# Value matmuls one step later in four attention stages, and rounded halves of rotated queries and keys made by ScalarE

## The chip, the cores and the metric

One core of one Trainium2 chip runs the whole program in one launch. The metric is the device time of one execution in microseconds (us). The kernel is written engine by engine: TensorE (PE), VectorE (DVE), ScalarE (ACT), GpSimd (POOL) and SyncE (SP, which issues the large transfers) each run their own list of instructions, and semaphores order them. Each engine takes its list in the order in which it is written.

## The reference, cut to what matters

The program is two decoder layers on 64 sequences of 128 tokens with 128 features. Each layer is a self-attention, a cross-attention (77 context rows) and a mixture of experts, each behind a layer norm and with a residual. The change touches the attentions alone:

```python
x = x + _L0_attn_ref(_layernorm(x), ...)             # A0: self
x = x + _L0_xattn_ref(_layernorm(x), ctx, ctx, ...)  # A1: cross
x = x + _L0_ffn_ref(_layernorm(x), ...)              # M0: experts
x = x + _L1_attn_ref(_layernorm(x), ...)             # A2: self, rotary, causal
x = x + _L1_xattn_ref(_layernorm(x), ctx, ctx, ...)  # A3: cross, relative bias
x = x + _L1_ffn_ref(_layernorm(x), ...)              # M1: experts

# one attention, 16 heads of 8 features
scores = einsum('bhtd,bhsd->bhts', q, k) * scale     # A2: causal mask; A3: + bias
attn = softmax(scores); out = einsum('bhts,bhsd->bhtd', attn, v)
```

In A2 the queries and keys are rotated first (`t * cos + rot * sin`).

## The kernel before

`program` runs A0, A1, M0, A2, A3, M1 one after the other. All four attentions are the function `attention`, with switches: `cross`, `biased`, `rope` and `causal` (both A2 alone), `rel` (A3 alone).

An attention is a software pipeline of steps k. Every step handles one half batch n (8 of the 16 heads of one sequence; 128 half batches). Every eighth step also starts a new group of four sequences: layer norm, transposition, projections to q, k and v, and the spreading of q and k through DRAM into `q_parts` and `k_parts`. The constants `T_AT`, `Q_AT`, `K_AT`, `V_AT`, `LS` say in which step each part stands; the loop body holds 16 steps. In what follows a step is named by its k modulo 8. Ahead of the change, with n counted from step k:

- Step k, PE: scores of n = k-20 with queries on the partitions (`ps_s`, L525; in A2 the mask is put there first, L511). They may only overwrite `ps_s` when DVE has taken the row maxima of the half batch before (`row_max_free`).
- Step k, DVE: row maxima of n = k-20 (L425).
- Step k, PE: the transposed scores of n = k-21 (`ps_st`, L544), and minus the row maxima added to them (L552). In A3 the L544 matmuls wait until DVE and ACT have put the bias there (L167, L164).
- Step k, ACT: exponential of n = k-21 from `ps_st` into `probs` (L366), two instructions.
- Step k, POOL, A2 alone: the part above the diagonal of `probs` for n = k-22 is set to zero (L300, called the select below), two instructions. Its semaphore, `kept_done`, is what the value matmuls of A2 wait for; in the other stages it is the exponential's.
- Step k, PE, last in the step: value matmuls of n = k-22 into `ps_o` (L630), 16 of them.
- Every second step: DVE turns `ps_o` over, takes reciprocals, normalizes and turns again (L409, L431, L434, L444; called the output group below); PE multiplies by `wo` a step later (L615); ACT copies that to `proj`; POOL adds it to `x` (L348).

PE's other work within a step stands between L552 and L615: the transposition of `h` in step 2 (L567), queries in step 3 (L578, L579), keys in step 4 (L590, L591), values in step 7 (L603). In A2 DVE multiplies by cosine and sine (L456, L458); POOL then adds the two products (L326), rounds to 16 bit (L332, the high half) and takes the remainder (L334, the low half). This is POOL's block for the queries in step 4 and for the keys in step 5. SP writes both halves to DRAM and reads them back spread out.

`probs` has four tiles of 512 columns: two half batches. The exponential of n waits until the value matmuls of n-2 are done.

Of the kernel before, what the change touches and what calls it, by code (L numbers as in the profile page):

```python
# [14 lines left out]
ACT = mybir.ActivationFunctionType  # L15
# [3 lines left out]
P = 128  # L19
# [7 lines left out]
NG = B // GB  # L27
# [10 lines left out]
T_AT, Q_AT, K_AT, V_AT = 10, 11, 12, 15  # L38
# [45 lines left out]
def attention(nc, c, name, w, ahead, spread, *, nk, scale, biased, rope, causal, rel, x_dram, ctx_dram):  # L84
# [9 lines left out]
    n_bodies = -(-(NP + LS + 7) // BODY)  # L94

    with ExitStack() as stack:
# [20 lines left out]
        probs = sb("probs", [P, 4, 512])  # L117
# [102 lines left out]
        with nc.Block() as block:  # L220
# [64 lines left out]
            def _(pool):  # L285
# [5 lines left out]
                def body(i):  # L291
                    for k in range(BODY):

                        off = k - LS - 2
                        if causal and valid(n := place(i, off, 1), NP):
                            for u in range(2):
                                pool.wait_ge(exp_done, 2 * n + u + 1)
                                pool.sem_inc(kept_from, 1)
                                both = probs[:, 2 * (off % 2) + u, :].rearrange("p (g t) -> p g t", g=4)
                                nc.gpsimd.affine_select(both, both, [[0, 4], [1, P]], ALU.is_ge, 0.0, base=0,  # L300
                                                        channel_multiplier=-1).then_inc(kept_done, 1)
# [16 lines left out]
                        for at, roped, part, whole, done, cut, hi, lo, stored, n_col in (  # L318
                            (Q_AT + 1, q_rope1, 0, q_all, q_done, q_cut, q_cut_hi, q_cut_lo, q_stored, GB * P),
                            (K_AT + 1, k_rope1, 1, k_all, k_done, k_cut, k_cut_hi, k_cut_lo, k_stored, cols),  # L320
                        ):
                            off = k - at
                            if off % 8 == 0 and valid(q := place(i, off, 8), NG):
                                if rope:
                                    pool.wait_ge(roped, 2 * q + 2)
                                    nc.gpsimd.tensor_tensor(whole[:], whole[:], rope_b[:, part], ALU.add).then_inc(done, 1)  # L326
                                pool.wait_ge(done, q + 1)
                                if not isinstance(q, int) or q >= 1:

                                    pool.wait_ge(stored, 64 * q)  # L330
                                pool.sem_inc(cut_from, 1)
                                nc.gpsimd.tensor_copy(cut[:, 0, :], whole[:, 0:n_col]).then_inc(hi, 1)  # L332
                                pool.wait_ge(hi, q + 1)
                                nc.gpsimd.tensor_tensor(cut[:, 1, :], whole[:, 0:n_col], cut[:, 0, :], ALU.subtract).then_inc(lo, 1)  # L334

                        off = k - LS - 4
# [5 lines left out]
                        off = k - LS - 6  # L342
# [11 lines left out]
            def _(act):  # L354
                def body(i):
                    for k in range(BODY):
# [3 lines left out]
                        for u in range(2):  # L360
                            if valid(n, NP):
                                act.wait_ge(st_made, 2 * n + u + 1)
                                if u == 0 and (not isinstance(n, int) or n >= 2):

                                    act.wait_ge(pv_made, n - 1)
                                nc.scalar.activation(probs[0:nk, 2 * (off % 2) + u, :], ps_st[0:nk, u, :], ACT.Exp,  # L366
# [4 lines left out]
                        off = k - LS - 5  # L371
# [7 lines left out]
                        if not rope and off % 8 == 0 and valid(q := place(i, off, 8), NG):  # L379
                            take_q(act, act_eng, q)  # L380
                        off = k - K_AT
# [9 lines left out]
            def _(dve):  # L391
# [6 lines left out]
                def body(i):  # L398
# [3 lines left out]
                    for k in range(BODY):  # L402

                        off = k - LS - 4
# [84 lines left out]
            def _(pe):  # L489
# [9 lines left out]
                def body(i):  # L499
                    for k in range(BODY):  # L500
# [106 lines left out]
                        off = k - LS - 5  # L607
# [9 lines left out]
                        off = k - LS - 2  # L617
                        if valid(n := place(i, off, 1), NP):
# [6 lines left out]
                            for u in range(2):  # L625
                                pe.wait_ge(probs_done, 2 * n + u + 1)
                                for g in range(4):
# [4 lines left out]
                                             probs[0:nk, 2 * t + u, g * P:(g + 1) * P].rearrange("p (b t) -> p b t", t=32),  # L632
# [1247 lines left out]
```

## Time and profile before

| | |
|---|---|
| median of 3 runs | 2452.28 us (2443.05 to 2462.63) |
| the profiled execution, its own time | 2448.92 us |
| its span, first to last instruction | 2447.1 us |
| mean granted TensorE clock | 0.859 of 2.4 GHz |
| busy: PE, DVE, ACT, POOL | 77%, 67%, 44%, 52% of the span |

The rows below are of the profiled execution, with times from the start of its span. Busy time is an average over stages with different limits, so the stages are read apart. The four attentions fill about 30 to 325 us (A0), 350 to 640 (A1), 1360 to 1790 (A2) and 1835 to 2228 (A3).

### The profile page before, as it was taken

What the parts mean: (1) busy time and instruction counts of PE and PEld (TensorE: products, weight loads), DVE (VectorE), ACT (ScalarE), POOL (GpSimd) and SP (SyncE); (2) the same over time, 40 slices, a digit from 0 to 9 for tenths busy, and PEclk for the clock granted to TensorE, in tenths of its full rate; (3) what the DMA queues carried; (4) which work ended last, traced back from release to release, by engine and by line L of the source; (5) the groups of instructions that cost most, each with busy time, mean ns of one, the idle gap of its engine ahead of it and who ended that gap; (6) DMA issues with size and microseconds to landing.
All of it is one profiled execution on the core that took longest, in us unless ns stands there. A gap on an engine that the chain in (4) does not pass through costs nothing. (4 is left out here: it accounts for less than half of the span.)

```text
span 2447.1 us, 73739 instructions
## 1 busy us (share of the span) xinstructions
PE 1890.6 (77%) x26676; PEld 1284.3 (52%) x26676; DVE 1636.2 (67%) x4308; ACT 1073.6 (44%) x2119; POOL 1275.1 (52%) x1517
## 2 busy tenths in 40 slices
PE   5888969999779558776773789899848988885543
PEld 3666647777667435444442455455525665564532
DVE  4888847777767667555452577677737887875752
ACT  3666636666434225444441343334415665662121
POOL 4555535555226248888885677777733333321133
PEclk8999979999769669888886899999968998996556
DMA  5323323333211024433334322221213222223224
GB/s 168 122 103 115 127 82 99 106 104 103 74 39 42 27 68 79 80 67 68 66 54 88 104 71 71 84 86 69 70 48 93 69 87 64 75 71 105 56 69 104
DMA packets 207871, 200.38 MB, mean 82 GB/s; under 512 B 38331, under 2 KB 179771, under 8 KB 207675
## 3 DMA queue, kind: packets, MB, share of 16 engines
q1 hardware_dynamic: 182395, 178.62, 23.6%
q0 software_dynamic: 25344, 20.01, 5.7%
q8 instruction: 83, 1.36, 0.2%
q14 instruction: 49, 0.40, 0.1%
HBM read 110.83 MB, written 91.92 MB: 83 GB/s over the span
## 5 line engine op out<-in xcount | busy, mean ns | idle before, releaser
L366 ACT ACTIVATE A_probs<-A_ps_st 128x512 f32<-128x512 f32 (+1 forms) x1024 | 553.2, 591 | 564.5 <-PE A_ps_st L552 564.5
L425 DVE TENSOR_REDUCE A_row_max<-A_ps_s 128x4 bf16<-128x512 f32 (+1 forms) x1024 | 555.8, 564 | 177.3 <-PE A_ps_s L525 131.7
L630 PE MATMUL A_ps_o<-A_probs,A_v_ones 128*32 128x128 f32 (+1 forms) x8192 | 345.2, 285 | 31.3 <-POOL A_probs L300 29.5
L552 PE MATMUL A_ps_st<-minus_identb,A_row_max 128*128 128x128 bf16 (+1 forms) x4096 | 337.8, 228 | 0.0
L552 PEld LDWEIGHTS A_ps_st<-minus_identb,A_row_max 128*128 128x128 bf16 (+1 forms) x4096 | 251.1, 110 | 50.9 <-issue 5.4
L1446 POOL DMA_INDIRECT acc<-M_experts_res,M_index x144 | 228.5, 1587 | 79.4 <-issue 42.6
L630 PEld LDWEIGHTS A_ps_o<-A_probs,A_v_ones 128*32 128x32 f32 (+1 forms) x8192 | 195.4, 111 | 130.3 <-POOL A_probs L300 35.8
L1431 POOL DMA_INDIRECT M_experts_rows<-table,M_index x144 | 168.3, 1169 | 160.6 <-issue 152.8
L544 PE MATMUL A_ps_st<-A_q_parts,A_k_parts 32*128 32x128 f16 (+1 forms) x4096 | 215.0, 225 | 42.4 <-DVE A_ps_st L167 22.6
L525 PE MATMUL A_ps_s<-A_k_parts,A_q_parts 32*128 32x128 f16 (+1 forms) x4096 | 187.3, 212 | 36.9 <-DVE A_row_max L425 31.1
L525 PEld LDWEIGHTS A_ps_s<-A_k_parts,A_q_parts 32*128 32x128 f16 x4096 | 107.8, 95 | 194.3 <-issue 119.2
L300 POOL TENSOR_SCALAR_AFFINE_SELECT A_probs<-A_probs 128x512 f32<-128x512 f32 x256 | 157.7, 640 | 73.2 <-ACT A_probs L366 73.1
L348 POOL TENSOR_TENSOR x<-x,A_proj 128x128 f32 (+1 forms) x256 | 117.2, 458 | 144.1 <-ACT A_proj L164 98.2
L409 DVE STREAM_TRANSPOSE A_turned<-A_ps_o 128x256 f32<-128x256 f32 x256 | 111.8, 437 | 91.7 <-PE A_ps_o L630 87.8
L332 POOL CAST A_q_cut<-A_q_all 128x512 f16<-128x512 f32 x64 | 39.0, 609 | 241.9 <-ACT A_q_all L162 142.5
L544 PEld LDWEIGHTS A_ps_st<-A_q_parts,A_k_parts 32*128 32x128 f16 (+1 forms) x4096 | 130.4, 105 | 56.5 <-DVE A_ps_st L167 40.1
L307 POOL TENSOR_TENSOR A_rstd<-A_var_eps,minus_half 128x4 f32<-128x4 f32 x64 | 65.2, 1018 | 178.5 <-DVE A_var_eps L483 178.3
L1474 ACT ACTIVATE M_experts_act_g<-M_experts_ps_g 128x512 f32<-128x512 f32 x128 | 76.4, 597 | 139.5 <-PE M_experts_ps_u L1647 139.5
L434 DVE TENSOR_TENSOR A_normed<-A_turned,A_recip 128x128 f32<-128x128 f32 x256 | 132.5, 518 | 0.3
L1551 DVE TENSOR_TENSOR M_experts_hid<-M_experts_act_g,M_experts_ps_u 128x512 f32<-128x512 f32 x128 | 88.0, 688 | 60.6 <-ACT M_experts_act_g L1474 57.3
L1623 PE MATMUL M_experts_ps_d<-M_experts_out_hi,M_experts_hid_hi 128*128 128x128 f16 x576 | 123.0, 247 | 1.6 <-DVE M_experts_res L1537 1.6
L1624 PE MATMUL M_experts_ps_d<-M_experts_out_lo,M_experts_hid_hi 128*128 128x128 f16 x576 | 122.2, 246 | 0.0
(221 smaller groups left out, 4051.5 us busy)
## 6 DMA issues: line engine op xcount, KB each, us to landing
spread_q<-A_q_cut SPq DMA_DIRECT2D x256, 128.0 KB, 1.8
A_q_parts<-spread_q SPq DMA_DIRECT2D x64, 512.0 KB, 4.1
spread_k<-A_k_cut SPq DMA_DIRECT2D x128, 128.0 KB, 1.8
A_k_parts<-spread_k SPq DMA_DIRECT2D x32, 512.0 KB, 4.6
spread_k<-A_k_cut SPq DMA_DIRECT2D x128, 77.0 KB, 2.3
A_k_parts<-spread_k SPq DMA_DIRECT2D x32, 308.0 KB, 4.0
table<-M_h SPq DMA_DIRECT2D x32, 256.0 KB, 2.4
A_cT<-in_ctxT SPq DMA_DIRECT2D x32, 154.0 KB, 2.9
```

Of the source, the lines that this page charges most:

```text
L300: nc.gpsimd.affine_select(both, both, [[0, 4], [1, P]], ALU.is_ge, 0.0, base=0, channel_multiplier=-1).then_inc(kept_done, 1)
L366: nc.scalar.activation(probs[0:nk, 2 * (off % 2) + u, :], ps_st[0:nk, u, :], ACT.Exp, scale=scale).then_inc(exp_done, 1)
L425: nc.vector.tensor_reduce(row_max[:, 2 * (off % 2) + u, :], ps_s[:, u, 0:4 * nk].rearrange("p (g k) -> p g k", g=4), AX.X, ALU.max).then_i ...
L434: nc.vector.tensor_tensor(normed[:].rearrange("p (m e v) -> p m e v", m=8, e=2), turned[:, :, 0:18].rearrange("p m (e v) -> p m e v", e=2) ...
L525: ins = mm(ps_s[:, u, g * nk:(g + 1) * nk], q_parts[at, par, g, r * P:(r + 1) * P], k_parts[at, par, g, r * nk:(r + 1) * nk], start=fresh, ...
L544: mm(ps_st[0:nk, u, g * P:(g + 1) * P], k_parts[at, par, g, r * nk:(r + 1) * nk], q_parts[at, par, g, r * P:(r + 1) * P], start=g == 0 and ...
L552: ins = mm(ps_st[0:nk, u, g * P:(g + 1) * P], row_max[:, jj + u, g:g + 1].to_broadcast([P, nk]), c.minus_identb[:], start=False, stop=g == ...
L630: ins = mm(into[:, :, t, :], v_ones[0:nk, par, H * r + 4 * (2 * t + u) + g, from_:from_ + VW], probs[0:nk, 2 * t + u, g * P:(g + 1) * P].r ...
L1431: nc.gpsimd.indirect_dma_start(out=rows[:, e % 2, t, :], out_offset=None, in_=table, in_offset=bass.IndirectOffsetOnAxis(ap=index[:, e, t: ...
L1446: nc.gpsimd.indirect_dma_start(out=acc, out_offset=bass.IndirectOffsetOnAxis(ap=index[:, e, hh * nh + t:hh * nh + t + 1], axis=0), in_=res ...
L1623: mm(to, hi, out_hi[:, par, ch, :], start=ch == 0, stop=False)
L1624: mm(to, hi, out_lo[:, par, ch, :], start=False, stop=False)
```

## The change

The value matmuls move one step later, from n = k-22 to n = k-23 in step k. All that follows them moves with them: the output group, the projection by `wo`, its copy, the bias and the addition to `x`. So the output group goes from the even steps to the odd ones, and the projection by `wo` from the odd to the even ones. `probs` gets eight tiles, and the exponential of n now waits for the value matmuls of n-4. The projection to values (`V_AT`) moves from step 7 to step 0. The exponential and the select stay where they were. In A2 the high halves of queries and keys are now made by ScalarE, each in the same step as POOL's block, behind that step's exponentials and the copy of `proj`; POOL goes on to the low half when ScalarE is done.

```diff
-T_AT, Q_AT, K_AT, V_AT = 10, 11, 12, 15
+T_AT, Q_AT, K_AT, V_AT = 10, 11, 12, 16
-        probs = sb("probs", [P, 4, 512])
+        probs = sb("probs", [P, 8, 512])
...
                                 pool.sem_inc(cut_from, 1)
-                                nc.gpsimd.tensor_copy(cut[:, 0, :], whole[:, 0:n_col]).then_inc(hi, 1)
+                                if not rope:
+                                    nc.gpsimd.tensor_copy(cut[:, 0, :], whole[:, 0:n_col]).then_inc(hi, 1)
                                 pool.wait_ge(hi, q + 1)
...
-        off = k - LS - 6       # POOL, x + proj
+        off = k - LS - 7
...
-                                if u == 0 and (not isinstance(n, int) or n >= 2):
-                                    act.wait_ge(pv_made, n - 1)
+                                if u == 0 and (not isinstance(n, int) or n >= 4):
+                                    act.wait_ge(pv_made, n - 3)
...
-                        off = k - LS - 5       # ACT, copy to proj
+                        off = k - LS - 6
...
+                            off = k - at        # at = Q_AT + 1, K_AT + 1
+                            if rope and off % 8 == 0 and valid(q := place(i, off, 8), NG):
+                                act.wait_ge(done, q + 1)
+                                if not isinstance(q, int) or q >= 1:
+                                    act.wait_ge(stored, 64 * q)
+                                nc.scalar.activation(cut[:, 0, :], whole[:], ACT.Copy).then_inc(hi, 1)
...
-                        off = k - LS - 4       # DVE, output group
+                        off = k - LS - 5
...
-                        off = k - LS - 5       # PE, projection by wo
+                        off = k - LS - 6
...
-                        off = k - LS - 2       # PE, value matmuls
+                        off = k - LS - 3
```

What this does to the lists is seen in the part of A2 that is written out ahead of its loop. ScalarE before, steps 2 to 6 (`x2` is one half batch):

```order
L164 ACTIVATE A_proj<-A_ps_c 128x128
L366 ACTIVATE A_probs<-A_ps_st 128x512 x2
L164 ACTIVATE A_hT<-A_ps_a 128x512
L366 ACTIVATE A_probs<-A_ps_st 128x512 x2
L164 ACTIVATE A_proj<-A_ps_c 128x128
L366 ACTIVATE A_probs<-A_ps_st 128x512 x4
L164 ACTIVATE A_proj<-A_ps_c 128x128
```

ScalarE now, the same steps:

```order
L164 ACTIVATE A_proj<-A_ps_c 128x128
L164 ACTIVATE A_hT<-A_ps_a 128x512
L367 ACTIVATE A_probs<-A_ps_st 128x512 x4
L164 ACTIVATE A_proj<-A_ps_c 128x128
L392 ACTIVATE A_q_cut<-A_q_all 128x512
L367 ACTIVATE A_probs<-A_ps_st 128x512 x2
L392 ACTIVATE A_k_cut<-A_k_all 128x512
L367 ACTIVATE A_probs<-A_ps_st 128x512 x2
L164 ACTIVATE A_proj<-A_ps_c 128x128
```

The queries' high half stands behind the copy of step 4's projection, and the keys' high half stands ahead of the exponentials of step 6. GpSimd before, steps 3 to 7 (the select is L300):

```order
L300 AFFINE_SELECT A_probs<-A_probs 128x512 x4
L326 TENSOR_TENSOR A_q_all<-A_q_all,A_rope_b 128x512
L332 CAST A_q_cut<-A_q_all 128x512
L334 TENSOR_TENSOR A_q_cut<-A_q_all,A_q_cut 128x512
L348 TENSOR_TENSOR x<-x,A_proj 128x128
L300 AFFINE_SELECT A_probs<-A_probs 128x512 x2
L326 TENSOR_TENSOR A_k_all<-A_k_all,A_rope_b 128x512
L332 CAST A_k_cut<-A_k_all 128x512
L334 TENSOR_TENSOR A_k_cut<-A_k_all,A_k_cut 128x512
L300 AFFINE_SELECT A_probs<-A_probs 128x512 x2
```

GpSimd now, steps 4 to 7:

```order
L300 AFFINE_SELECT A_probs<-A_probs 128x512 x2
L326 TENSOR_TENSOR A_q_all<-A_q_all,A_rope_b 128x512
L335 TENSOR_TENSOR A_q_cut<-A_q_all,A_q_cut 128x512
L300 AFFINE_SELECT A_probs<-A_probs 128x512 x2
L326 TENSOR_TENSOR A_k_all<-A_k_all,A_rope_b 128x512
L335 TENSOR_TENSOR A_k_cut<-A_k_all,A_k_cut 128x512
L349 TENSOR_TENSOR x<-x,A_proj 128x128
L300 AFFINE_SELECT A_probs<-A_probs 128x512 x4
```

The two casts are gone from the list, and the select of step 6 still stands behind the whole block for the keys, with an addition to `x` now ahead of it. TensorE before, end of step 4 and step 5:

```order
L590 MATMUL A_ps_a<-A_hT,A_wk_rot 128x512
L591 MATMUL A_ps_a<-A_hT,A_wk 128x512
L630 MATMUL A_ps_o<-A_probs,A_v_ones 32x4x32 x8
L511 MATMUL A_ps_s<-A_maskb,minus_identb 128x512 x2
L525 MATMUL A_ps_s<-A_k_parts,A_q_parts 128x128 x8
L544 MATMUL A_ps_st<-A_q_parts,A_k_parts 128x128 x8
L552 MATMUL A_ps_st<-minus_identb,A_row_max 128x128 x8
L615 MATMUL A_ps_c<-A_wo,A_outT 128x128
```

TensorE now, the same place:

```order
L602 MATMUL A_ps_a<-A_hT,A_wk_rot 128x512
L603 MATMUL A_ps_a<-A_hT,A_wk 128x512
L627 MATMUL A_ps_c<-A_wo,A_outT 128x128
L642 MATMUL A_ps_o<-A_probs,A_v_ones 32x4x32 x8
L523 MATMUL A_ps_s<-A_maskb,minus_identb 128x512 x2
L537 MATMUL A_ps_s<-A_k_parts,A_q_parts 128x128 x8
L556 MATMUL A_ps_st<-A_q_parts,A_k_parts 128x128 x8
L564 MATMUL A_ps_st<-minus_identb,A_row_max 128x128 x8
```

The projection by `wo` went from step 5 into step 4, behind the keys; the value matmuls stand at the same place of a step but belong to the half batch before.

## Rows read from the trace of the kernel before

**Rows 1.** Busy time by stretch: window, length, engines (count), TensorE clock, DMA, GB/s.
```profile
1360.00:1790.00 430.00, 381.48 (x5800) 219.23 (x5798) 304.51 (x695) 168.26 (x350) 316.25 (x452) 0.94 0.22 75
1835.00:2228.00 393.00, 351.54 (x5738) 235.38 (x5737) 307.40 (x789) 241.05 (x476) 116.44 (x165) 0.92 0.24 72
```

**Rows 2.** Page: value matmuls, idle before them; waits 1340 to 1840 us: total, times, longest.
```profile
L630 PE MATMUL A_ps_o<-A_probs,A_v_ones 128*32 128x128 f32 (+1 forms) x8192 | 345.2, 285 | 31.3 <-POOL A_probs L300 29.5
...
PE A_ps_o L630 <- POOL A_probs L300: 29.5, 37, 2.0
```

**Rows 3.** Timeline of TensorE in A2, one period: start, length, line, count, [idle before].
```profile
1500.72 0.61 PE L511 MATMUL A_ps_s<-A_maskb,minus_identb 128*128 128x512 bf16 x2
...
1503.30 0.60 PE L511 MATMUL A_ps_s<-A_maskb,minus_identb 128*128 128x512 bf16 x2 [0.22 <-DVE A_row_max L425]
...
1504.19 0.62 PE L552 MATMUL A_ps_st<-minus_identb,A_row_max 128*128 128x128 bf16 x8
1506.53 0.43 PE L630 MATMUL A_ps_o<-A_probs,A_v_ones 128*32 128x128 f32 x8 [1.72 <-POOL A_probs L300]
...
1507.71 1.03 PE L511 MATMUL A_ps_s<-A_maskb,minus_identb 128*128 128x512 bf16 x2
...
1509.24 1.03 PE L552 MATMUL A_ps_st<-minus_identb,A_row_max 128*128 128x128 bf16 x8
1510.07 1.24 PE L603 MATMUL A_ps_a<-A_wv,A_hT 128*128 128x128 f32 x8
1511.14 0.39 PE L615 MATMUL A_ps_c<-A_wo,A_outT 128*128 128x128 f32 x2
...
1512.04 0.61 PE L511 MATMUL A_ps_s<-A_maskb,minus_identb 128*128 128x512 bf16 x2
...
1514.58 0.61 PE L511 MATMUL A_ps_s<-A_maskb,minus_identb 128*128 128x512 bf16 x2 [0.46 <-DVE A_row_max L425]
...
1517.63 0.61 PE L511 MATMUL A_ps_s<-A_maskb,minus_identb 128*128 128x512 bf16 x2 [0.21 <-DVE A_row_max L425]
...
1520.15 0.60 PE L511 MATMUL A_ps_s<-A_maskb,minus_identb 128*128 128x512 bf16 x2
...
1524.16 0.61 PE L511 MATMUL A_ps_s<-A_maskb,minus_identb 128*128 128x512 bf16 x2
...
1527.96 0.39 PE L511 MATMUL A_ps_s<-A_maskb,minus_identb 128*128 128x512 bf16 x1
```

**Rows 4.** Timeline of GpSimd in A2, steps 5 and 6.
```profile
1501.34 1.22 POOL L300 TENSOR_SCALAR_AFFINE_SELECT A_probs<-A_probs 128x512 f32<-128x512 f32 x2
1502.53 1.27 POOL L326 TENSOR_TENSOR A_k_all<-A_k_all,A_rope_b 128x512 f32<-128x512 f32 x1
1503.99 0.61 POOL L332 CAST A_k_cut<-A_k_all 128x512 f16<-128x512 f32 x1 [0.19 <-POOL A_k_all L326]
1504.68 1.15 POOL L334 TENSOR_TENSOR A_k_cut<-A_k_all,A_k_cut 128x512 f16<-128x512 f32 x1
1505.79 1.27 POOL L300 TENSOR_SCALAR_AFFINE_SELECT A_probs<-A_probs 128x512 f32<-128x512 f32 x2
1507.04 0.45 POOL L348 TENSOR_TENSOR x<-x,A_proj 128x128 f32 x1
```

**Rows 5.** Timeline of ScalarE in A2, steps 5, 6 and 7.
```profile
1502.05 1.08 ACT L366 ACTIVATE A_probs<-A_ps_st 128x512 f32<-128x512 f32 x2 [2.71 <-PE A_ps_st L552]
...
1504.63 1.08 ACT L366 ACTIVATE A_probs<-A_ps_st 128x512 f32<-128x512 f32 x2 [1.33 <-PE A_ps_st L552]
...
1511.57 0.28 ACT L164 ACTIVATE A_proj<-A_ps_c 128x128 f32<-128x128 f32 x1 [0.59 <-PE A_ps_c L615]
```

**Rows 6.** Busy time and TensorE clock behind that wait, columns as in rows 1.
```profile
1506.90:1510.30 3.40, 3.24 (x39) 1.77 (x36) 0.88 (x2) 0.41 (x1) 1.76 (x4) 0.50 0.66 213
```

**Rows 7.** Waits, 1835 to 2228 us (A3): of VectorE, and of TensorE.
```profile
DVE A_row_max L425 <- DVE A_stats L475: 9.8, 38, 1.0
...
PE A_ps_st L544 <- DVE A_ps_st L167: 22.6, 26, 1.3
```

More of the change, by code:

```diff
@@ L93, in attention @@
     cols = GB * nk
-    n_bodies = -(-(NP + LS + 7) // BODY)
+    n_bodies = -(-(NP + LS + 8) // BODY)
     with ExitStack() as stack:
@@ L298, in body @@
                                 pool.sem_inc(kept_from, 1)
-                                both = probs[:, 2 * (off % 2) + u, :].rearrange("p (g t) -> p g t", g=4)
+                                both = probs[:, 2 * (off % 4) + u, :].rearrange("p (g t) -> p g t", g=4)
                                 nc.gpsimd.affine_select(both, both, [[0, 4], [1, P]], ALU.is_ge, 0.0, base=0,
@@ L362, in body @@
                                 act.wait_ge(st_made, 2 * n + u + 1)
-                                if u == 0 and (not isinstance(n, int) or n >= 2):
-                                    act.wait_ge(pv_made, n - 1)
-                                nc.scalar.activation(probs[0:nk, 2 * (off % 2) + u, :], ps_st[0:nk, u, :], ACT.Exp,
+                                if u == 0 and (not isinstance(n, int) or n >= 4):
+                                    act.wait_ge(pv_made, n - 3)
+                                nc.scalar.activation(probs[0:nk, 2 * (off % 4) + u, :], ps_st[0:nk, u, :], ACT.Exp,
                                                      scale=scale).then_inc(exp_done, 1)
@@ L380, in body @@
                             take_q(act, act_eng, q)
+                        for at, whole, done, cut, hi, stored in (
+                            (Q_AT + 1, q_all, q_done, q_cut, q_cut_hi, q_stored),
+                            (K_AT + 1, k_all, k_done, k_cut, k_cut_hi, k_stored),
+                        ):
+                            off = k - at
[4 more added lines that the diff above has]
+                                nc.scalar.activation(cut[:, 0, :], whole[:], ACT.Copy).then_inc(hi, 1)
                         off = k - K_AT
@@ L402, in body @@
                     for k in range(BODY):
-                        off = k - LS - 4
+                        off = k - LS - 5
                         b = place(i, off, 2)
@@ L631, in body @@
                                              v_ones[0:nk, par, H * r + 4 * (2 * t + u) + g, from_:from_ + VW],
[L632 removed]
+                                             probs[0:nk, 2 * (off % 4) + u, g * P:(g + 1) * P].rearrange("p (b t) -> p b t", t=32),
                                              start=u == 0, stop=u == 1,
```

## The prediction

> **What bounds the kernel now.** I read the busy time by stretch first. It sets A2 apart: 430 us of the span of 2447 us, with a TensorE clock of 0.94, and GpSimd busy for 316 us of them, against 116 us of 393 in A3 [rows 1]. Then the page's groups and the waits: of 31.3 us that TensorE stands idle ahead of value matmuls in the whole program, 29.5 us are waits for the select on GpSimd, and the waits list of A2's surroundings has all of them, 37 times, up to 2.0 us [rows 2]. A0, A1 and A3 hardly lose anything there: taking the value matmuls later can pay in A2 alone.
>
> Then the timeline, one period of eight steps [rows 3]. The L511 rows are the starts of steps 5, 6, 7, 0, 1, 2, 3, 4, 5, so the steps last 2.58, 4.41, 4.33, 2.54, 3.05, 2.52, 4.01 and 3.80 us, 27.24 in all. Steps 3 and 4 are long because of the queries and keys. Step 6 is long because its value matmuls wait 1.72 us. GpSimd's rows say why [rows 4]: the select of step 6 starts at 1505.79, though its exponentials had ended at 1502.05 + 1.08 = 1503.13 [rows 5]; between them stands the block for the keys, 1502.53 to about 1505.8. Step 7 has no such wait and still lasts 4.33 us: TensorE's clock is 0.94 over the stage [rows 1], but 0.50 in the stretch behind the wait [rows 6], that is 1.2 instead of 2.4 GHz. The mask pair, 0.54 from its start to the next row's at 1503.84 in step 6, is listed with 1.03 instead of 0.60 [rows 3].
>
> Without the wait step 6 would last about 2.54, as step 0 does, which also has the output group on VectorE: 1.87 less. Step 7 at the full clock is 0.89 to the end of the scores (1503.30 to 1504.19), 0.42 of L552 (half of 1509.24 to 1510.07, which ran at 0.50), 1.07 of values and 0.90 of L615 with the value matmuls (1510.07, 1511.14, 1512.04): 3.28, or 1.05 less. So the late select costs **2.9 us a period**. Sixteen groups make sixteen blocks for keys, but the first is over before there are half batches to select: 15 periods.
>
> **The change, part by part.**
>
> *Value matmuls a step later.* They now need the select of the step before, so each select has a whole step more, 2.5 us at least, against a lateness of 1.72 + 0.16. If all of it is hidden, 15 x 2.9 = 43.5 us go. Next is the cycle of scores, row maxima and scores that holds the plain steps at 2.5 us; TensorE waits there already, 0.46 and 0.21 us [rows 3].
>
> *Rounding on ScalarE.* The engine is idle enough (rows 5 show waits of 1.2 to 2.7 us), and an activation of this size takes about what an exponential does: 1.08 for two, so about 0.6; bounds from 0.28, a quarter of the columns, to 1.08 [rows 5]. But GpSimd's low half waits for it, so GpSimd is not rid of the 0.61 [rows 4]; it only waits instead. And in step 4 the rounding stands behind the copy of `proj`, which waits for L615, and that now stands behind the keys. I count from the start of step 3. Step 4 starts at 3.7, its L615 comes at 3.7 + 0.89 + 0.42 + 1.98 (keys: 3.80 less 1.82 for scores, L552 and value matmuls, 0.90 - 0.39) = 7.0, its copy starts 0.43 later (1511.14, 1511.57) and ends at 7.6 to 7.7, the high half ends at 8.2, the low half (1.15) at 9.4, the select of step 5 (1.22) at 10.6, the keys' sum (1.27) at 11.9, their high half at 12.6, low half at 13.8, the addition to `x` (0.45) at 14.2, the select of step 6 at 15.4, its first half 0.6 earlier. TensorE gets to its value matmuls in step 7 at 3.7 + 4.2 + 2.5 + 2.5 + 1.3 = 14.2. It waits about 0.7 for the first half and 0.3 for the second. Part of that would have been spent on the row maxima, which allow the next step at 12.9 + 2.5 = 15.4; the value matmuls end at 15.8. Left is **0.5 us a period**. The bounds: nothing, if the chain is 0.5 shorter; 2.5, if it is 1 us longer and the clock falls again. The keys' high half also holds the exponentials of step 6 back to 12.5 instead of 11.7 (L552 + 0.44, as 1504.19 to 1504.63); the transposed scores of step 7 need them at 13.4 and get them at 13.6. That costs nothing as long as the row maxima bound the step.
>
> Here a rule of the Trainium skill speaks against the change: "TensorE: Matmul & The Clock Gate", in the section on the array of 32x32 parts, has ScalarE, VectorE and GpSimd take their instructions strictly in order. The trace agrees: the select of step 6 stood 2.66 us behind a block that it does not need. By that rule the high half can't pass the waiting copy; if it could, the half would be ready at 6.5, nothing of the 0.5 would be left, and the sum would be 7.5 us lower.
>
> *Output group, projection and values in other steps, A2.* By steps, at the full clock: 2.54 for steps 5, 6, 7 and 1 (bound by the maxima); 3.28 for step 0, which has the values now; 2.52 + 0.39 = 2.91 for step 2, 4.01 - 0.39 = 3.62 for step 3, 3.80 + 0.39 = 4.19 for step 4, as L615 goes from the queries to the keys. The sum is 24.16, against 27.24 - 2.92 = 24.32 before without the late select: nothing, I say.
>
> *The same in A0, A1 and A3.* Row maxima of odd steps now wait for fresh statistics of the even step, 9.8 us in A3, 38 times [rows 7]; the output group now stands in odd steps and its first transposition comes ahead of that wait, so it covers it. That is a gain of 0 to about 10 us a stage. Against it, L615 (0.39) sits in the same steps as transposition, keys and values, and leaves step 3, where the queries gave it cover: four times a period, 0 to 0.39 x 4 x 16 = 25 us a stage if nothing hid it. In A3 the bias also waits for the output group [rows 7], before and now. I take -5 for the three, with -25 to +25.
>
> *Ends of the stages.* One batch of value matmuls more behind the last exponential, under 0.6 us four times: +2.
>
> The sum: 15 x (2.9 - 0.5 + 0.05, the steps' 24.32 - 24.16 taken in part) = 36.8; 2447.1 - 36.8 - 5 + 2 = 2407.3 of span. The profiled execution's own time is 1.8 above its span, so **2409 us** against 2448.9. The median of the runs, 2452.28, stands 3.4 above the profiled execution, inside the runs' scatter of 20 us.
>
> **The rivals.**
>
> *The wait moves to step 7 and keeps its price.* Five things stand in a row between L615 of step 4 and the select of step 6. If each is 0.2 late, TensorE waits 1.7 us again, the clock falls again, and a period gains 2.9 - 2.5 = 0.4: 2449 - 6 - 3 = 2440; half as bad, 2425. For it: GpSimd's block is as long as before. Against it: TensorE has a whole step of slack for the select of step 5, and the wait of 1.72 that drew the clock down is more than twice what I work out.
>
> *Slower: the clock in A3.* There TensorE waits 22.6 us for the bias from VectorE [rows 7], with the clock at 0.92 already [rows 1]. The waits come in the step behind an output group, which will be the even ones, and L615, transposition, keys and values stand behind the wait and no longer ahead of it. If each of the four waits grows by 0.4 and one more stretch of a period falls to 1.2 GHz (1 us in step 7 above, so about 2 for two steps), that is 3.6 us x 16 = 58 us: 2409 + 58 = 2467. It decides once a period of A3 loses 36.8 / 16 = 2.3 us more than before. Against it: the queries now stand ahead of such a wait, and the sum of waits stays about the same by my count.
>
> *More than forecast.* No lateness in step 7 (7.5 us) and all three stages gain from the covered statistics (15 us): 2386.
>
> **How the numbers follow.** The forecast, 2392 to 2424, has 0.62; the better case, down to 2375, 0.12; the wait in step 7, 2424 to 2442, 0.20; A3's clock 0.06. The range of 2383 to 2436 leaves out half of the better case, a quarter of the second and all of the last: 0.17. About 1% (24 us) is what a measurement of this kernel can tell from no change: faster is below 2428, slower above 2477. The forecast, the better case and a quarter of the moved wait are faster: 0.79. The rest of that wait and most of A3's case are the same: 0.17. Slower: 0.04.
>
> **What would show it.** Right, if in A2 no value matmul waits over 1 us for the select, the 0.50 clock behind every block for keys is gone (above 0.97 for the stage), and a period lasts 24 to 25 us; if GpSimd waits some 2 us for ScalarE in the block for queries and 0.7 in that for keys; and if A0, A1 and A3 each keep their length within 8 us. Wrong, if TensorE waits in step 7 for the select with the clock at 0.50 behind it, or if A2's gain of some 37 us comes back as longer steps in A3 or A1.

## The result and the profile after

| | before | after |
|---|---|---|
| median of the runs made side by side | 2451.07 us (6 runs, 2438.1 to 2462.63) | 2381.27 us (6 runs, 2374.44 to 2388.63) |
| ratio | | 0.9718, interval 0.9693 to 0.9742 |
| profiled execution, its span | 2447.1 us | 2375.3 us |
| mean granted TensorE clock | 0.859 | 0.872 |

The change makes the kernel 2.8% faster, some 70 us where the prediction's sum has 40 (2449 to 2409); 2381.3 lies just below its range. To see where, I cut both spans at the first and the last row maxima of each stage. Busy time by stretch, columns as in [rows 1], A2 and A3 before:

```profile
1364.30:1781.44 417.14, 372.75 (x5710) 215.06 (x5711) 299.31 (x683) 164.98 (x342) 312.42 (x445) 0.94 0.22 76
1839.04:2220.44 381.40, 342.71 (x5642) 230.29 (x5642) 304.49 (x781) 236.47 (x467) 114.08 (x162) 0.93 0.25 72
```

The same view after, A0, A1, A2 and A3:

```profile
33.95:319.75 285.80, 262.18 (x5381) 185.07 (x5382) 246.62 (x622) 183.57 (x371) 149.00 (x224) 0.98 0.32 111
356.22:630.07 273.85, 267.38 (x5381) 199.12 (x5381) 195.12 (x636) 170.47 (x356) 139.72 (x223) 0.98 0.34 101
1361.44:1738.90 377.46, 353.88 (x5694) 207.96 (x5695) 289.07 (x680) 182.13 (x373) 292.88 (x415) 0.99 0.24 84
1798.29:2148.38 350.09, 320.61 (x5626) 218.09 (x5626) 282.13 (x779) 236.40 (x467) 112.83 (x161) 0.98 0.27 79
```

A0 and A1 lasted 288.5 and 275.9 before, so they give 2.7 and 2.1. A2 gives 39.7, A3 31.3. All that lies between and around the stages takes 3.9 more, which makes up the 71.8 between the spans. In A2 and A3 the first figure behind the length is TensorE's busy time. It falls by 18.9 and 22.1 us for nearly the same matmuls: that is the clock (0.94 to 0.99, 0.93 to 0.98). The rest of each length, in which TensorE stands idle, falls from 44.4 to 23.6 and from 38.7 to 29.5. A2 was forecast so; A3 was not.

**A2.** The timeline of TensorE after, one period, columns as in [rows 3]; L523 is L511 of before, L615 the values, L642 the value matmuls:

```profile
1542.07 0.60 PE L523 MATMUL A_ps_s<-A_maskb,minus_identb 128*128 128x512 bf16 x2
...
1543.42 1.11 PE L615 MATMUL A_ps_a<-A_wv,A_hT 128*128 128x128 f32 x8
...
1545.26 0.61 PE L523 MATMUL A_ps_s<-A_maskb,minus_identb 128*128 128x512 bf16 x2
...
1547.79 0.61 PE L523 MATMUL A_ps_s<-A_maskb,minus_identb 128*128 128x512 bf16 x2 [0.45 <-DVE A_row_max L437]
...
1550.48 0.60 PE L523 MATMUL A_ps_s<-A_maskb,minus_identb 128*128 128x512 bf16 x2
...
1554.27 0.61 PE L523 MATMUL A_ps_s<-A_maskb,minus_identb 128*128 128x512 bf16 x2
...
1558.29 0.61 PE L523 MATMUL A_ps_s<-A_maskb,minus_identb 128*128 128x512 bf16 x2
...
1560.81 0.61 PE L523 MATMUL A_ps_s<-A_maskb,minus_identb 128*128 128x512 bf16 x2 [0.44 <-DVE A_row_max L437]
...
1563.23 0.61 PE L523 MATMUL A_ps_s<-A_maskb,minus_identb 128*128 128x512 bf16 x2
...
1565.24 0.42 PE L642 MATMUL A_ps_o<-A_probs,A_v_ones 128*32 128x128 f32 x8 [0.31 <-POOL A_probs L300]
1565.82 0.43 PE L642 MATMUL A_ps_o<-A_probs,A_v_ones 128*32 128x128 f32 x8 [0.16 <-POOL A_probs L300]
1566.18 0.60 PE L523 MATMUL A_ps_s<-A_maskb,minus_identb 128*128 128x512 bf16 x2
```

Steps 0 to 7 last 3.19, 2.53, 2.69, 3.79, 4.02, 2.52, 2.42 and 2.95: 24.11 against 27.24. Step 7 still waits 0.31 and 0.16 for the select, but the mask pair behind that wait takes 0.60, not 1.03. The list of waits has what is left of [rows 2], and GpSimd's waits for the rounded halves. From the waits of TensorE and of GpSimd in A2 (total, times, longest):

```profile
PE A_ps_o L642 <- POOL A_probs L300: 6.4, 26, 0.4
...
POOL A_q_cut L335 <- ACT A_q_cut L392: 32.2, 15, 2.3
...
POOL A_k_cut L335 <- ACT A_k_cut L392: 11.1, 15, 0.7
```

**A3.** The prediction read 22.6 us of waits for the bias there [rows 7] and let them stand. The timeline of before shows what one of the longest does, in step 0 of a period (VectorE's normalization and its copy of the bias, GpSimd's work on `h`) and at the scores behind it, which are TensorE's step 1:

```profile
2019.88 1.04 POOL L313 TENSOR_TENSOR A_h<-x,A_mean_var 128x512 f32<-128x512 f32 x1 [0.28 <-POOL A_rstd L307]
...
2020.06 1.01 DVE L434 TENSOR_TENSOR A_normed<-A_turned,A_recip 128x128 f32<-128x128 f32 x1
...
2021.34 0.66 DVE L167 COPY A_ps_st<-A_biasT 77x512 f32<-77x512 f32 x1
...
2022.06 0.44 PE L544 MATMUL A_ps_st<-A_q_parts,A_k_parts 32*77 32x128 f16 x8 [1.17 <-DVE A_ps_st L167]
```

and busy time behind it, columns as in [rows 1]:

```profile
2022.42:2028.80 6.38, 6.38 (x74) 4.61 (x72) 4.33 (x12) 3.75 (x8) 0.48 (x2) 0.50 0.00 0
```

The normalization takes 1.01 beside GpSimd; the bias stands behind it; TensorE waits 1.17; then it is busy for all of 6.38 us (steps 1 and 2) at 0.50, the 1.2 GHz level. It is the pattern of [rows 2] and [rows 6] over again, in another stage with another cause.

Not every such wait has a fall behind it. A3 of before has eleven waits for VectorE's bias of 1.13 to 1.29 us, one to a period; behind seven of them the clock fell to 0.50, behind four it stayed at 1.00. One of the four, a wait of 1.16 that ended at 1972.89:

```profile
1973.30:1979.70 6.40, 6.18 (x102) 4.36 (x101) 5.24 (x15) 4.76 (x10) 0.46 (x1) 1.00 0.00 0
```

So the price of a fall can be read from the same matmuls, from L552 behind the wait to the queries (L579), with the fall and without it:

```profile
2022.42 1.07 PE L552 MATMUL A_ps_st<-minus_identb,A_row_max 128*77 128x128 bf16 x8
...
2030.31 1.08 PE L579 MATMUL A_ps_a<-A_hT,A_wq 128*128 128x512 f32 x2
```

```profile
1973.24 0.64 PE L552 MATMUL A_ps_st<-minus_identb,A_row_max 128*77 128x128 bf16 x8
...
1979.01 1.08 PE L579 MATMUL A_ps_a<-A_hT,A_wq 128*128 128x512 f32 x2
```

They take 7.89 us with it and 5.77 without: 2.1 us for this fall, beside the wait itself. That is less than half of the 6.38. After the change the longest wait for VectorE's bias is 0.7. From the waits of TensorE in A3 after:

```profile
PE A_ps_st L556 <- ACT A_ps_st L164: 17.9, 47, 0.6
PE A_ps_st L556 <- DVE A_ps_st L167: 11.2, 20, 0.7
```

Over the whole program the view of the tile has min, median and max (ns) of the normalization, before and after:

```profile
L434 DVE TENSOR_TENSOR A_normed<-A_turned,A_recip x256: 273/402/1271, 46.0 to 2228.6; 128x128 f32<-128x128 f32 x128
```

```profile
L446 DVE TENSOR_TENSOR A_normed<-A_turned,A_recip x256: 269/277/785, 48.9 to 2156.4; 128x128 f32<-128x128 f32 x128
```

### The profile page after: what moved, and what is told of

Its sections match the earlier page's. It is cut to its first block and busy times, and to the rows that moved or that the text cites. A ratio compares the mean times of both kernels' runs of the same rounds, so it can differ in the third digit from the quotient of the medians.

```text
span 2375.3 us, 73819 instructions
## 1 busy us (share of the span) xinstructions
PE 1850.5 (78%) x26674; PEld 1267.7 (53%) x26676; DVE 1589.3 (67%) x4308; ACT 1090.3 (46%) x2151; POOL 1258.9 (53%) x1485
## 5 line engine op out<-in xcount | busy, mean ns | idle before, releaser
L642 PE MATMUL A_ps_o<-A_probs,A_v_ones 128*32 128x128 f32 (+1 forms) x8192 | 335.1, 280 | 8.9 <-POOL A_probs L300 6.4
L564 PE MATMUL A_ps_st<-minus_identb,A_row_max 128*128 128x128 bf16 (+1 forms) x4096 | 328.9, 225 | 0.0
L564 PEld LDWEIGHTS A_ps_st<-minus_identb,A_row_max 128*128 128x128 bf16 (+1 forms) x4096 | 244.0, 108 | 49.3 <-issue 2.1
L642 PEld LDWEIGHTS A_ps_o<-A_probs,A_v_ones 128*32 128x32 f32 (+1 forms) x8192 | 193.1, 110 | 107.1 <-ACT A_probs L367 27.3
L537 PE MATMUL A_ps_s<-A_k_parts,A_q_parts 32*128 32x128 f16 (+1 forms) x4096 | 184.6, 210 | 28.9 <-DVE A_row_max L437 23.6
L300 POOL TENSOR_SCALAR_AFFINE_SELECT A_probs<-A_probs 128x512 f32<-128x512 f32 x256 | 157.6, 643 | 19.6 <-ACT A_probs L367 19.5
L1637 PE MATMUL M_experts_ps_d<-M_experts_out_hi,M_experts_hid_lo 128*128 128x128 f16 x576 | 121.2, 246 | 0.0
L1616 PE MATMUL M_experts_ps_t<-ident,M_experts_rows 128*128 128x128 f32 x144 | 30.3, 342 | 110.1 <-DMA M_experts_rows<-table,M_index 110.1
L167 DVE COPY A_ps_st<-A_biasT 77x512 f32<-77x512 f32 x128 | 87.0, 680 | 41.6 <-ACT A_probs L367 39.6
```

The costliest lines, as they stand in the source:

```text
L537: ins = mm(ps_s[:, u, g * nk:(g + 1) * nk], q_parts[at, par, g, r * P:(r + 1) * P], k_parts[at, par, g, r * nk:(r + 1) * nk], start=fresh, ...
L564: ins = mm(ps_st[0:nk, u, g * P:(g + 1) * P], row_max[:, jj + u, g:g + 1].to_broadcast([P, nk]), c.minus_identb[:], start=False, stop=g == ...
L642: ins = mm(into[:, :, t, :], v_ones[0:nk, par, H * r + 4 * (2 * t + u) + g, from_:from_ + VW], probs[0:nk, 2 * (off % 4) + u, g * P:(g + 1 ...
L1637: ins = mm(to, lo, out_hi[:, par, ch, :], start=False, stop=ch == CK - 1)
```

## Experiments

Lengths in us of A2 and A3, from first to last row maxima, come from each run's one profiled execution; the time is the median of its runs, the ratio that to runs of before on the same chip.

| kernel | time | ratio, interval | A2 | A3 |
|---|---|---|---|---|
| before (the profiled execution of the start) | 2451.1 | | 417.1 | 381.4 |
| the change | 2381.3 | 0.9718, 0.9693 to 0.9742 | 377.5 | 350.1 |
| the change, roundings on GpSimd | 2377.6 | 0.9713, 0.9683 to 0.9743 | 368.3 | 351.4 |
| before, roundings on ScalarE | 2451.7 | 1.001, 0.9993 to 1.0027 | 413.7 | 368.8 |
| value matmuls two steps later | 2384.8 | 0.973, 0.9698 to 0.9762 | 361.8 | 366.2 |
| before, group's work later | 2398.6 | 0.9796, 0.9769 to 0.9822 | 408.8 | 350.0 |
| before, V_AT 16 alone | 2415.9 | 0.9854, 0.9837 to 0.987 | 413.1 | 360.0 |
| before, bias first | 2421.2 | 0.9869, 0.9851 to 0.9887 | 417.0 | 354.8 |
| before, query halves later | 2444.1 | 0.9977, 0.996 to 0.9994 | 416.4 | 378.2 |
| two steps later and group later | 2377.9 | 0.971, 0.969 to 0.9729 | 371.0 | 352.2 |
| the change, V_AT 15 | 2364.0 | 0.9641, 0.9618 to 0.9664 | 369.0 | 347.7 |
| the change, rounding ahead of the copy | 2377.7 | 0.9699, 0.9681 to 0.9716 | 370.2 | 348.8 |
| the change, roundings on GpSimd, bias first | 2371.3 | 0.9671, 0.9655 to 0.9687 | 370.3 | 350.7 |
| two steps later, bias first | 2369.3 | 0.9663, 0.9646 to 0.9679 | 361.8 | 346.5 |

**Which part of the change made A2 faster.** The roundings apart from the rest, in both directions. First the changed kernel without them:

```
+(GpSimd)  tensor_copy(cut[:, 0, :], whole) also where rope
-(ScalarE) activation(cut[:, 0, :], whole[:], ACT.Copy)
```

> The changed kernel with the rounded halves of A2 back on GpSimd; value matmuls stay one step later. Stage lengths are taken from the first to the last row maxima: A2 417 us before, 377.5 in the changed kernel. Theory of the prediction (ScalarE's rounding behind the copy of the projection makes GpSimd wait 2.2 and 0.7 us a period and leaves 0.5 us a period in step 7): A2 gets 7 us shorter than in the changed kernel, about 370, with no wait for the select over 0.2 us, and the total is about 2374. Rival (GpSimd is short of time and freeing it of two casts is what helps): A2 grows by about 15 x 1.2 = 18 us to 395.

and then the kernel before with them alone:

```
-(GpSimd)  tensor_copy(cut[:, 0, :], whole) where rope
+(ScalarE) activation(cut[:, 0, :], whole[:], ACT.Copy), behind the copies of its step
```

> The kernel before with the rounded halves of A2 made by ScalarE and nothing else. Theory (the low half waits for the rounding, wherever it is made): A2 stays at 417 within 8 us, the select of step 6 is as late as before and TensorE waits 25 to 35 us in all for it; total 2452 within 10. Rival (the rounding on ScalarE alone shortens GpSimd's block): the select comes 0.6 to 1.2 us earlier in each of 15 periods, A2 is 10 to 25 us shorter and the clock drops behind the wait go.

Alone the roundings are worth nothing that can be measured (1.001), and TensorE's waits for the select stay (28.0 us). In the first run these waits are gone from the list, and A2 is 9.2 us shorter than with the change, 0.6 a period: the move of the value matmuls and of what follows them is the gain, and the roundings take a little of it back. The times (0.9713 and 0.9718) don't tell the two kernels apart. In the profile A1, where the two do not differ, was 5.5 longer (279.4), all of it TensorE's busy time: the low clock with which A1 starts rose to 1.00 at 380.3, and at 367.3 with the change. The second run also gives a warning: its A3 has the code of before and lasted 368.8 and not 381.4, with a clock of 0.97. TensorE's waits for VectorE's bias are those of before (22.4 us, up to 1.3), but the clock fell behind four of them and not seven. How often it falls in A3 of before differs from one execution to the next, so its length in one profile is good to some 12 us only. (That execution, 2430.4 us, was the fastest of its eleven by 15.)

The cause of those 9.2 us was tested by order alone, with the roundings on ScalarE:

```
+(ScalarE) rounding of queries and keys
 (ScalarE) copy of proj, copy of hT
-(ScalarE) rounding of queries and keys
```

> The changed kernel, where ScalarE's list has the roundings of queries and keys ahead of the copy of proj (and of hT) of the same step. With the changed kernel GpSimd waits 2.24 us for the rounding of the queries, which stands behind a copy that waits for L615. If ScalarE takes its list strictly in order, that wait falls below 1.2 us, step 7 no longer waits for the select (3.01 to about 2.55 us) and A2 comes from 377.5 to 368 to 371, as with the roundings on GpSimd (368.3); the time is 2368 to 2377. If the copy isn't what holds the rounding, A2 stays at 376 to 379 and the time at 2378 to 2384.

GpSimd's timeline in the step of the queries:

```profile
1560.86 1.16 POOL L335 TENSOR_TENSOR A_q_cut<-A_q_all,A_q_cut 128x512 f16<-128x512 f32 x1 [0.84 <-ACT A_q_cut L382]
```

The wait fell from 2.3 to 0.84, value matmuls wait no more for the select, and A2 took 370.2, as expected; the time, 2377.7, lay just above its range. So the rounding did stand behind a copy it does not need. This agrees with the rule of "TensorE: Matmul & The Clock Gate" in the Trainium skill, section on the array of 32x32 parts, by which ScalarE takes its instructions strictly in order.

**Where A3's gain comes from.** The first theory: the output group left the even steps, in two of which GpSimd works, so the normalization is short and the bias early. Its rival: the value matmuls' slack. Two runs set them apart. The changed kernel with everything from the value matmuls on one more step later, which puts the output group back into even steps:

```
-PE value matmuls LS + 3, output group LS + 5, L615 LS + 6, x LS + 7
+PE value matmuls LS + 4, output group LS + 6, L615 LS + 7, x LS + 8
```

> The changed kernel with value matmuls, output group and what follows two steps later than before instead of one: more slack for the select, and the output group is back in the even steps. A3 is 381 us before and 350 in the changed kernel, which the prediction did not see. Theory 1 (A3 gains because the output group left the steps in which GpSimd works on the same memory, so that the normalization takes 0.3 instead of 1.0 us in steps 0 and 4 and the bias comes earlier): A3 goes back to 375 to 385, the normalization takes about 1.0 us again in steps 0 and 4, the clock of A3 falls to 0.92 or 0.93. Theory 2 (A3 gains because the value matmuls have a step more, as in A2): A3 stays at 350 or below. A2 by either: 370 to 380.

and the kernel before with the group's own work one step later, and the value matmuls as they were:

```
-LN_AT = 0;  RSTD_AT = 8;  T_AT, Q_AT, K_AT, V_AT = 10, 11, 12, 15
+LN_AT = 1;  RSTD_AT = 9;  T_AT, Q_AT, K_AT, V_AT = 11, 12, 13, 17
```

> The kernel before with the work of a new group (layer norm, GpSimd's part, transposition, queries, keys, values) one step later each, values two; value matmuls and output group stay where they were. So the output group and the group's work meet as in the changed kernel, but the value matmuls have no more slack. Theory 1 (what meets what in a step): A3 falls to 350 to 358, normalization about 0.3 us everywhere but one step; A2 keeps its wait for the select, 25 us or more in all, and 405 to 425 us; total about 2422. Theory 2 (slack): A3 stays at 375 to 385 and the total at 2452 within 10.

The second settles that the value matmuls are not needed for it: they stand where they stood, and A3 is 350.0, as with the change. Its time, 2398.6, was 23 us below what was expected, as A0, A1 and A2 also became shorter, by 5.3, 3.0 and 8.3 us.

The first was between the two theories, 366.2. But the end of its A3 had the low clock, where before, the change and most other runs had 1.00. The end of A3 in this run, and in the run below that is the same but for the bias, columns as in [rows 1]:

```profile
2126.20:2154.05 27.85, 27.85 (x344) 17.89 (x343) 15.49 (x39) 14.17 (x28) 1.82 (x4) 0.50 0.01 2
```

```profile
2111.50:2139.41 27.91, 24.64 (x462) 16.54 (x460) 21.46 (x54) 18.91 (x38) 2.26 (x5) 1.00 0.01 3
```

By the matmuls of the two (344 and 462), some 7 of the 366.2 us are due to that, an estimate; no run shows why the clock fell there. Its A2, 361.8, was shorter than the 370 to 380 expected: no value matmul waits for the select, and GpSimd waits at most 1.1 for the queries' rounding.

In the two runs, that with two steps and that with the group's work later, V_AT had moved against the rest of the group's work. That made a third candidate, the projection of the values, tried alone:

```
-T_AT, Q_AT, K_AT, V_AT = 10, 11, 12, 15
+T_AT, Q_AT, K_AT, V_AT = 10, 11, 12, 16
```

> The kernel before with one number of the change: V_AT 15 to 16, so that the projection of values, its copy by ScalarE and DVE's copies of the same group stand in step 0 and no longer in step 7. In the runs so far A3 (first to last row maxima) lasted 381.4 us before, 350.1 with the change, 350.0 where only the group's work was moved against the output group (V_AT two later), 366.2 where the value matmuls came two steps later and the output group was back in even steps with V_AT 16. If the output group's meeting with GpSimd in steps 0 and 4 is the whole of A3's gain (theory 1), A3 stays at 372 to 384 and the time at 2440 to 2452. If the step of the values carries half of it (theory 2), A3 comes to about 366 and the time to 2425 to 2437; if it carries all, A3 is 350 to 355 and the time about 2420.

The timeline of that kernel, A3, step 0 (TensorE's values and the scores behind them, VectorE's normalization):

```profile
2006.66 1.05 PE L603 MATMUL A_ps_a<-A_wv,A_cT 128*77 128x128 f32 x8
...
2007.13 1.01 DVE L434 TENSOR_TENSOR A_normed<-A_turned,A_recip 128x128 f32<-128x128 f32 x1
...
2009.13 0.42 PE L544 MATMUL A_ps_st<-A_q_parts,A_k_parts 32*77 32x128 f16 x8 [0.24 <-DVE A_ps_st L167]
```

Theory 1 falls as the whole story. The normalization is as long as ever (1.01), but TensorE has the values to do in the meantime (1.05), waits 0.24 where it waited 1.17, and its clock falls once in the middle of A3 and not seven times: 34.5 us for one number (27 of them in the stages of the one profile, 21.4 in A3). What matters is the wait, not how it is made short. Two more edits bear on its cause. VectorE's bias ahead of the normalization:

```
+            put_bias(dve, "dve", n, off % 2, 0, bias_put0)   # A3, behind the second row maxima
             (normalization, transposition of the output group)
-            put_bias(dve, "dve", n, off % 2, 0, bias_put0)
```

> The kernel before, where in A3 VectorE's copy of the bias into ps_st (L167) stands ahead of the normalization and the transposition (L434, L444) of the output group instead of behind them. Nothing else moves. Theory 1a (the normalization of about 1.0 us in steps 0 and 4 costs because the bias stands behind it, and TensorE waits for the bias, 22.6 us in all, 26 times): these waits fall under 8 us, the normalization stays near 1.0 us in steps 0 and 4, A3 comes to 355 to 368 and the time to 2420 to 2435. Rival 1b (the lateness goes through the row maxima and statistics behind it, not the bias): the waits for the bias move to another cause and A3 stays at 372 to 384, the time at 2440 to 2452.

From the waits of TensorE in A3, the first row of the list (VectorE's bias stood above it before, and has no row now):

```profile
PE A_ps_st L542 <- ACT A_ps_st L164: 20.1, 62, 0.6
```

The wait is gone and A3 takes 354.8, though its last 21.4 us ran at 0.50 (some 5 us, by the same estimate as above). But the normalization, expected to stay near 1.0, took 0.46 at most, as 0.66 us later GpSimd is mostly done; so this run too leaves open what the meeting with GpSimd costs by itself. The run that was to tell that:

```
-(Q_AT + 1, q_rope1, 0, ...)                    # GpSimd's split of the queries
+(Q_AT + (2 if rel else 1), q_rope1, 0, ...)
```

> The kernel before, where in A3 GpSimd splits the queries into halves one step later (step 5 instead of 4, ahead of the split of the keys). It takes GpSimd's work out of step 4, in which an output group stands; the work of step 0 stays. If the normalization is long because GpSimd works at the same time, it falls in step 4 from 1.02 to about 0.3 us and stays near 0.96 in step 0; A3 loses half of what the meeting costs, 8 to 15 us, the time comes to 2432 to 2443. If the normalization is long for another reason (its own order or the row maxima ahead), it stays at 1.0 in step 4 and A3 at 372 to 384.

did not: GpSimd had nothing to do in between and did the split at the same time as before, against VectorE: it began 0.9 us ahead of the normalization in both kernels. From the timelines of GpSimd and VectorE of that run:

```profile
2035.28 0.61 POOL L332 CAST A_q_cut<-A_q_all 128x512 f16<-128x512 f32 x1
2035.97 1.16 POOL L334 TENSOR_TENSOR A_q_cut<-A_q_all,A_q_cut 128x512 f16<-128x512 f32 x1
...
2036.19 1.09 DVE L434 TENSOR_TENSOR A_normed<-A_turned,A_recip 128x128 f32<-128x128 f32 x1
```

A step in the program is not a time: an engine that is ahead does it at once.

The last question is what V_AT gives inside the change, where the output group's new place ends the wait by itself:

```
-T_AT, Q_AT, K_AT, V_AT = 10, 11, 12, 16
+T_AT, Q_AT, K_AT, V_AT = 10, 11, 12, 15
```

> The changed kernel with V_AT back at 15, so that the values stand in step 7 again; the output group stays in odd steps. In A3 before, TensorE waits 1.17 us for the bias in step 0 behind the output group, and its clock is at 0.50 in steps 1 and 2 (3.7 us a period). The move of the values alone took that away (wait 0.24, no low clock there, A3 360.0 against 381.4). Theory W (this one wait is two thirds of A3's gain, and each of the change's two moves, values or output group, ends it by itself): no wait over 0.8 us and no low clock in steps 0 to 2 here either, A3 350 to 362, the time 2377 to 2392. Rival V (only the values' step does it): A3 370 to 382, the wait and the low clock are back, the time 2398 to 2412.

Its timeline in A2, steps 7 and 0:

```profile
1555.40 0.61 PE L523 MATMUL A_ps_s<-A_maskb,minus_identb 128*128 128x512 bf16 x2
...
1556.93 1.11 PE L615 MATMUL A_ps_a<-A_wv,A_hT 128*128 128x128 f32 x8
1557.97 0.65 PE L642 MATMUL A_ps_o<-A_probs,A_v_ones 128*32 128x128 f32 x16
1558.55 0.60 PE L523 MATMUL A_ps_s<-A_maskb,minus_identb 128*128 128x512 bf16 x2
...
1560.97 0.60 PE L523 MATMUL A_ps_s<-A_maskb,minus_identb 128*128 128x512 bf16 x2
```

A3 is 347.7: the output group's place is enough there. Over all runs A3 is 346.5 to 360.0 where TensorE has no wait of over 1 us for VectorE's bias left (366.2 with two steps later), and 368.8 to 381.4 where it has. And the kernel is 17 us faster than the change, which was not expected (2377 to 2392); it has the lowest median of all runs. In step 7 the values fill the time in which TensorE waited for the select (3.15 against 2.95 us), and step 0 is rid of them (2.42 against 3.19): 0.57 a period, 8.4 us in A2, 4.7 in A0, 2.7 in A1, 2.4 in A3. So the four corners are:

| | values in step 7 | values in step 0 |
|---|---|---|
| value matmuls and output group as before | 2450 | 2415.9 |
| both one step later, roundings on ScalarE | 2364.0 | 2381.3 |

The same number is worth -34 in the upper row and +17 in the lower.

**Versions put together.** Two steps later, with the group's work later as well:

```
 value matmuls LS + 4, output group LS + 6, L615 LS + 7, x LS + 8
+LN_AT = 1;  RSTD_AT = 9;  T_AT, Q_AT, K_AT, V_AT = 11, 12, 13, 17
```

> The changed kernel with value matmuls, output group and what follows them one more step later (two later than before, as in the run with two steps, whose A2 lasted 361.8 us) and the group's work one step later too (LN_AT 1, RSTD_AT 9, T, Q, K 11, 12, 13, V_AT 17), so that the output group keeps the place against GpSimd's work that it has in the changed kernel (A3 350.1 us). If A3's gain depends on that place alone and A2's on the slack of the selects, the two add up: A2 360 to 364, A3 348 to 354, A0 and A1 as in the changed kernel, the time 2355 to 2368. If the second step of delay is what made A3 slower in the run with two steps, A3 stays at about 366 and the time at 2375 to 2385.

A3 came as expected (352.2), A2 did not (371.0 where 360 to 364 stood), nor did the time (2377.9, not 2355 to 2368): the place of the output group against the group's work that suits A3 costs A2 9 us against the run with the output group in even steps. GpSimd's waits for the queries' rounding are back at 2.3 us there. Then the bias ahead of the normalization, with the edit shown above, first on top of the change with the roundings on GpSimd, then on top of the value matmuls two steps later:

> The changed kernel with the roundings back on GpSimd (A2 368.3 us alone) and, in A3, VectorE's copy of the bias ahead of the normalization. If TensorE's waits for VectorE's bias (11.2 us in A3 of the changed kernel, 20 times) still set the steps, they go and A3 comes from 350 to 340 to 345; A2 stays at 368, the time is 2364 to 2372. If the row maxima or ScalarE's half of the bias (17.9 us, 47 times) take their place, A3 stays at 347 to 352 and the time at 2374 to 2380.

> The kernel with value matmuls and what follows two steps later than before (output group in even steps, A2 361.8 us, A3 366.2) with VectorE's copy of the bias ahead of the normalization in A3. In that run TensorE still waited 10.0 us for VectorE's bias in A3, 19 times, in step 4 above all. If this wait is what is left, A3 comes to 345 to 355 with A2 at 362, and the time to 2362 to 2375: the fastest of the runs. If not, A3 stays at 362 to 368 and the time at 2380 to 2387.

In the first TensorE waited for VectorE's bias no more, but for ScalarE's half, 26.7 us against 17.9, and A3 stayed at 350.7: the rival was right, though the time, 2371.3, lay in the other theory's range (A1 was 4.5 shorter than in the run without the bias moved). In the second, where the waits behind the output group of step 4 were still there, A3 went from 366.2 to 346.5, some 7 of it the clock at its end, and the time to 2369.3.

## Why the prediction was right or wrong

- **The late select in A2, 2.9 a period: right.** A2 lost 39.7 us where 36.8 stood. The waits of value matmuls for the select went from 29.5 to 6.4 us, none over 0.4; the clock of the stage is 0.99 (above 0.97 was forecast).
- **Steps of A2: right to 0.22.** Forecast 3.28, 2.54, 2.91, 3.62, 4.19, 2.54, 2.54 and 2.54 + 0.5 for steps 0 to 7; they took 3.19, 2.53, 2.69, 3.79, 4.02, 2.52, 2.42 and 2.95.
- **Rounding on ScalarE: right.** GpSimd waits up to 2.3 and 0.7 us for the two, as forecast. (The idle stretches of ScalarE in [rows 5] are 0.59 to 2.71 us, not 1.2 to 2.7; the sum doesn't use them.) The lateness of 0.5 a period that this leaves was 0.6 by taking the roundings off ScalarE and 0.5 by putting them ahead of the copy (7.3 us, where 7.5 stood).
- **A0, A1 and the ends: right in size.** -2.7 and -2.1 us; the stretches outside the stages took 3.9 more, where +2 stood. VectorE's waits for fresh statistics are gone from A1 and A3 as forecast (8.9 and 9.8 us before), but A1 gained only 2.1.
- **A3: wrong, and it is the step that made the forecast miss.** "The same in A0, A1 and A3" took -5 for the three, with -25 as its bound; A3 alone gave 31.3. The step that failed is that in A3 "the bias also waits for the output group [rows 7], before and now", and that "the sum of waits stays about the same by my count". TensorE's waits for VectorE's bias went from 22.6 to 11.2 us, and all eleven of over 1 us went. The prediction counted the 22.6 as a sum and did not look where the longest stand: once a period, behind VectorE's step 0, and behind seven of the eleven TensorE's clock fell. Of the 31.3, 22.1 are TensorE's busy time and 9.2 its idle time. How large the first part is depends on the execution of before that one compares with: against A3 of the run with the roundings alone it is 8.3, and the idle time 10.4. Both the output group's new place (A3 at 347.7 with V_AT 15) and the values' (360.0) end that wait. The clock of 0.92 in A3 was in [rows 1], and the same tax had been worked out for A2 a paragraph earlier; the stage was only asked what the change could spoil. The rival "Slower: the clock in A3" had this mechanism, with the wrong sign. That the moves made for A2 ended that wait is luck: nothing in the prediction asked for it.
- **Edits counted as zero.** That V_AT 16 would carry L615 and the values into one step was priced as a part of 0 to 25 us of loss, hidden, and in A2 as nothing. It costs some 17 us in all, as the run with V_AT 15 shows.
- **The wait that moves to step 7** came smaller than forecast, 0.31 and 0.16 us where 0.7 and 0.3 stood, and drew no clock down. The worse forms of that rival did not come.

What stays open: how much of the 1.17 us is due to the normalization's length beside GpSimd, since no run took GpSimd's work away from it alone (by the rows an estimate of 0.74, its 1.01 less the 0.27 that it takes by itself); why the clock fell behind seven of eleven waits of nearly the same length; and why it rises later at the start of A1 in some executions, or falls at the end of A3.

## What to carry to other kernels

Ask of every stage whose granted clock is below full which wait stands ahead of the fall: here a wait of 1.17 us cost, beside itself, 2.1 us where the clock fell behind it, and an edit meant for another stage ended it. Put a block of matmuls that is not needed soon into the step in which TensorE waits anyway, and try it again when that wait is gone: the same number gave 34 us in one version and cost 17 in the other. Work that another engine waits for now (the bias) goes ahead of work whose result is needed later (the normalization), but it gains only where that wait is the last to end: in one of the three runs another wait took its place.

## What the runs showed of the hardware

- VectorE's normalization, which reads two tiles of SBUF, takes 0.27 to 0.28 us by itself and 1.0 to 1.27 where a GpSimd operation on two tiles begins just ahead of it: started at 2020.06, it ended at 2021.07, GpSimd's at 2020.92; in the run with the query halves later 2037.28 and 2037.13. It ends 0.15 us behind GpSimd's in both, and with the bias first, where it met only the end of one, it took 0.46 at most. The transposition behind it, with one input, takes 0.31 every time. The Trainium skill's "SBUF — State Buffer", section "Who interferes with whom", has a port pair that VectorE and GpSimd share under an exclusive lock; these rows agree, as the normalization never ends ahead of GpSimd's operation in them.
- TensorE's granted clock fell to 1.2 GHz behind single waits between stretches of dense work, but not behind all of them: in the kernel before, behind seven of eleven waits of 1.13 to 1.29 us (A3) and ten of the twelve of 1.72 to 2.02 us that the trace of A2 lists. Waits of 1.16 and 1.73 us (ending at 1972.89 and 1723.04) left it at 1.00. With waits of up to 0.7 us at the same places, after the change, the stages hold 0.98 and 0.99; with the group's work later, A3 had two short falls behind waits of no more than 0.7.
